# Two graph layers with cosine attention: SyncE requests the adjacency's next half tile ahead of the unit's stores

## The diff under test

In each attention unit SyncE first loads ahead the mirrored blocks, as before. Then it now waits for the sign pass and requests the next half tile of the adjacency, where this unit has one, and only then issues the unit's stores of diagonal tiles and exponentials and the load of own tiles. The packed words still go last. No transfer is added or left out, and no other engine's program changes.

```diff
@@ def traffic(s, c) @@
                     if (c, k) == (1, 1):
                         load_x(s)
                     load_ahead(s, c, k)
+                    for tile, r in halves_packed(s, c, k):
+                        if tile < NT - 1:
+                            next_adj(tile, r)
                     keep_own(s, c, k)
                     keep_exps(s, c, k)
                     n = unit_at(s, c, k) + UNITS - 2
                     if n < UPS * NS:
                         load_own(n // UPS, n % UPS // UNITS, n % UNITS)
-                    for tile, r in halves_packed(s, c, k):
-                        if tile < NT - 1:
-                            next_adj(tile, r)
                     for tile in tiles_finished(s, c, k):
                         move_words(tile)
```

## The computation

```python
# layer 0: N = 4096, D = 256
Wh = x @ W.T
sim = Wh @ Wh.T / (norms * norms.T + 1e-8)
alpha = softmax(where((adj > 0) | eye(N), sim, -inf), axis=1)
x = layernorm(x + alpha @ Wh)
# layer 1
deg = sum(adj > 0, axis=1)
agg = (adj > 0) @ x / maximum(deg, 1)
out = concat([x @ W_self + b_self, agg @ W_nb + b_nb]) @ W_comb + b_comb
x = layernorm(x + relu(out))
```

## Baseline

| what | value |
|---|---|
| time, median of 3 | 860.45 us (859.35 to 862.93) |
| profiled execution | 859.25 us, span 857.6 us |
| granted TensorE clock, mean | 0.998 |
| TensorE matmuls busy | 830.8 us (97%) |
| VectorE busy | 616.6 us (72%) |
| ScalarE busy | 338.8 us (40%) |
| stores of exponentials | 112 of 256 KB and 6 of 192 KB |
| adjacency half tiles | 64 of 1024 KB, 6.6 us from issue to landing |

### Its profile

The page is one execution under the profiler, slowest core; times in us unless marked ns, Lnnn a source line. Parts: engine busy times, 40 slices in busy tenths (PEclk is TensorE's granted clock), DMA queues, the critical chain, the costliest instruction groups (busy, mean ns, idle before and its releaser), DMA issues.

```text
span 857.6 us, 15070 instructions
## 1 busy us (share of the span) xinstructions
PE 830.8 (97%) x5830; PEld 577.0 (67%) x5830; DVE 616.6 (72%) x1721; ACT 338.8 (40%) x427; POOL 30.5 (4%) x44
## 2 busy tenths in 40 slices
PE   6889999999999999999999999999999999999995
PEld 5766666666677767777777788885555555555585
DVE  3889976796797788689788796997455555555565
ACT  4899787766665565554544122221000000000000
POOL 1110000000000000000000000000000000000000
PEclk9999999999999999999999999999999999999999
DMA  8855999898989999999999998860211111111000
GB/s 307 269 188 172 281 301 317 262 317 244 283 254 312 244 263 241 285 259 265 252 252 228 229 188 169 168 130 10 50 41 25 32 44 25 31 44 25 26 26 26
DMA packets 198471, 151.87 MB, mean 177 GB/s; under 512 B 159872, under 2 KB 175872, under 8 KB 190208
## 3 DMA queue, kind: packets, MB, share of 16 engines
q1 hardware_dynamic: 198128, 150.65, 65.8%
q10 hardware_dynamic: 272, 0.26, 0.1%
HBM read 76.94 MB, written 35.91 MB: 132 GB/s over the span
## 4 chain that ended last, share of the span: by engine, by line
issue 89%; DVE 4%; PE 3%; ACT 2%; POOL 1%; DMA 1%; POOLq 0%; DVEq 0%; ACTq 0%
PE ps L510 1%; DVE mask L966 1%; PE ps L499 1%; DVE values L1043 1%; DVE mask L961 1%; PE ps L524 1%; ACT similar L774 1%; ACT square_junk L765 1%; DMA Ph<-in_L_gnn_W_dram 1%; ACT edges L784 0%; DVE exps_split L1073 0%; DVE Ph L1101 0%; POOL rstd L472 0%; DVE Pl L1101 0%; DVE mask L995 0%
## 5 line engine op out<-in xcount | busy, mean ns | idle before, releaser
L625 PE MATMUL ps<-values,Ph 128*128 128x257 f16 x1024 | 279.0, 272 | 1.7 <-ACT sums L849 1.7
L627 PE MATMUL ps<-values,Ph 128*128 128x256 f16 x1024 | 280.0, 273 | 0.0
L629 PE MATMUL ps<-values,Pl 128*128 128x257 f16 x1024 | 278.3, 272 | 0.0
L672 PE MATMUL ps<-mask,values 128*128 128x512 f16 x896 | 195.7, 379 | 0.4 <-DVE mask L995 0.4
L582 PE MATMUL ps<-similar 128*128 128x512 f16 (+2 forms) x864 | 188.0, 366 | 2.7 <-DVE exps_split L1073 2.7
L995 DVE TENSOR_SCALAR mask<-words 128x512 uint16<-128x512 uint16 (+1 forms) x544 | 127.6, 278 | 50.5 <-PE ps L672 46.3
L672 PEld LDWEIGHTS ps<-mask,values 128*128 128x128 f16 x896 | 87.6, 98 | 103.6 <-DVE mask L995 0.9
L822 ACT ACTIVATE ps<-ps,exp_bias 128x1024 f32<-128x1024 f32 (+5 forms) x80 | 76.1, 951 | 161.1 <-PE ps L582 161.1
L582 PEld LDWEIGHTS ps<-similar 128*128 128x128 f16 x864 | 82.7, 98 | 80.7 <-DVE exps_split L1073 3.8
L784 ACT ACTIVATE edges<-adj_in,minus_half 128x2048 uint8<-128x2048 int32 x64 | 128.6, 2010 | 16.8 <-DMA adj_in<-in_adj_dram 16.8
L1073 DVE TENSOR_TENSOR exps_split<-ps,exps_split 128x1024 f16<-128x1024 f32 (+5 forms) x80 | 84.3, 1054 | 62.4 <-ACT exps_split L833 61.9
(11 more groups left out here) (113 smaller groups left out, 566.7 us busy)
## 6 DMA issues: line engine op xcount, KB each, us to landing
adj_in<-in_adj_dram SPq DMA_DIRECT2D x64, 1024.0 KB, 6.6
kept_exps<-exps_split SPq DMA_DIRECT2D x112, 256.0 KB, 3.8
X<-in_x_dram SPq DMA_DIRECT2D x8, 512.0 KB, 5.0
out_dram<-similar SPq DMA_DIRECT2D x7, 512.0 KB, 2.9
mirror_in<-kept_exps SPq DMA_TRANSPOSE x130, 4.2
exps_split<-in_x_dram SPq DMA_DIRECT2D x4, 512.0 KB, 4.2
mirror_in<-in_x_dram SPq DMA_DIRECT2D x4, 512.0 KB, 4.9
kept_exps<-exps_split SPq DMA_DIRECT2D x6, 192.0 KB, 2.8
```

The source lines that it names most:

```text
L625: nc.tensor.matmul(out_ps[:, t, 0:D + 1], hi, row[:, 0:D + 1], start=first and kk == 0, stop=False, skip_group_check=True)
L627: nc.tensor.matmul(out_ps[:, t, 0:D], hi, row[:, LOW:LOW + D], start=False, stop=False, skip_group_check=True)
L629: last = nc.tensor.matmul(out_ps[:, t, 0:D + 1], lo, row[:, 0:D + 1], start=False, stop=end and kk == 1, skip_group_check=True)
L672: last = nc.tensor.matmul(ps[:, k, :], x1s[:, ds(jb, 1), at:at + P].rearrange("p o n -> p (o n)"), mask16[:, b, :], start=first and b == 0 ...
```

## A guess before measuring

The prediction took TensorE, busy 97% from about 67 to 520 us, to bound the kernel. From 860.45 us it took about 0.5 for the requests and added about 0.5 for late stores: 860.4 us, range 857.5 to 864.5 us.

## On the chip

Run time went up by 3.7%.

| | us |
|---|---|
| before, median | 859.9 (858.63 to 862.93) |
| changed, median | 892.69 (886.65 to 899.27) |
| ratio | 1.0374, 95% interval 1.0336 to 1.0413 |
| profiled execution of the changed kernel | 895.53, span 893.9 |

The change costs 32.8 us, 3.7%. The forecast was 860.4 us, with 857.5 to 864.5 as its range.

A forecast was written before the change was run, and what follows sets the result against it.

The forecast's parts named there:

- TensorE sets the time and a better order can return at most 4 to 5 us: From about 67 to 520 us TensorE is busy 97%; a better SyncE order returns 4 to 5 us at most.
- ScalarE's wait for adjacency data is worth nothing: ScalarE waits 16.8 us in 8 times for adjacency data; removing it mostly lengthens its 158.7 us wait for similarity products.
- The stores start after the sign pass, about 3 us later: The store at 128.24 us would start after its unit's sign pass, at about 131.5 us, 3 us later.
- The cast needs the store landed, 3.8 us after issue: ScalarE's cast two units on, some 10 us later, needs the store landed, 3.8 us after issue.
- the term of about 0.5 us for late stores: Stores issued later, behind the sign pass, add about 0.5 us to the kernel's 860.45 us.
- The cast's wait grows to 20 to 30 us and ScalarE's slack takes it up: ScalarE's cast waits 13.2 us for stores; this grows to 20 to 30 us, absorbed by its slack on products.
- 158.7 us of slack: ScalarE's waits for similarity products, 158.7 us in all, expected to take up the cast's longer wait for stores.
- The strongest way to a slower end: the cast and the low half hold the product bank, giving 868 us: Late stores hold cast, low half, product bank; TensorE idles 0.5 us in some 15 units; 868 us, chance 0.13.

## Looking back

### Why the prediction was wrong

The main cause of the 32.8 us (859.9 to 892.69 us) is that the change lets a 1 MB read of the adjacency set off some 0.4 us ahead of the 256 KB stores of each unit that has a half tile to request. Stores right behind such a read landed 6.7 us after issue in the median, and they are 60 of 112 now; in the kernel before 3 were, and the median of all 112 stores went from 3.8 to 6.1 us. ScalarE's cast, which needs their buffer, waits 91.0 us and not 13.2. VectorE's low halves follow the cast, and with them the banks for TensorE's next products come free late, so TensorE, which sets the time, runs dry. With the same order of transfers, but the stores reading another tile and the cast waiting for none of them, the kernel took 862.69 us, 1.0034 times its kernel before. With only the wait for the sign pass moved ahead of the stores, and the read still behind them, it took 867.67 us, 1.0085 times. So the late issue by itself gives about 7 us, and the read ahead adds about 25 to it. With the read ahead but no wait for the unit's own sign pass it took 922.15 us, 1.0664 times; the half tiles came later as well there, so that is no clean price of the read.

Point by point:

- *TensorE sets the time and a better order can return at most 4 to 5 us.* Right. From 100 to 450 us it had 2.0 us of idle time.
- *ScalarE's wait for adjacency data is worth nothing.* Nothing speaks against it. It went from 16.8 us to none, and the kernel became slower; where the cast waited for no store it was 7.5 us, and the kernel took 862.69 us, still no less than the 859.26 of its kernel before.
- *The stores start after the sign pass, about 3 us later.* The direction was right, the size was that of a special unit. The 3 us were read from one in which ScalarE first waited 3.5 us for adjacency data (row below), a wait that is gone in the changed kernel. Without it the sign pass starts right behind the cast and runs beside the low half. In one turn of the changed kernel (cast at 121.77 us, sign pass at 122.67, low half from 122.81 to 124.03) the stores were issued at 125.18, 1.15 us after the low half. The move alone costs the 7 us named above.

```profile
129.39 2.00 ACT L784 ACTIVATE edges<-adj_in,minus_half 128x2048 uint8<-128x2048 int32 x1 [3.46 <-DMA adj_in<-in_adj_dram]
```

- *The cast needs the store landed, 3.8 us after issue.* This is the step that failed, and with it the term of about 0.5 us for late stores, in whose place 32.8 us were measured. The landing time of the order before was carried over into an order that puts a 1 MB read just ahead. It rose to 6.1 us in the median of all stores, and to 6.5 and 8.2 us for the two of that turn. The trace of before could have told: its two stores at 123.95 us, 0.6 us behind a read, landed after 6.1 and 6.2 us. How much is ahead matters: with a quarter of the read (256 KB) ahead the stores landed in 4.0 us and the kernel took 1.0184 times its kernel before.
- *The cast's wait grows to 20 to 30 us and ScalarE's slack takes it up.* That the slack takes it up failed by itself as well: with the wait for the sign pass alone the cast's wait grew to 20.1 us, as forecast, and the kernel took 7 us more, not 0.5. In the changed kernel the wait grew to 91.0 us. The 158.7 us of slack was a sum over a whole stage; the loop over one of the two buffers is what counts. In the kernel before the casts from 97.53 to 158.00 us are twelve steps, 10.1 us for two, and TensorE was busy nearly throughout; in the changed kernel those from 97.80 to 165.89 us are twelve as well, 11.3 us for two, and 12.15 us in the turn described. Twelve casts were already waiting for stores in the kernel before, 13.2 us in all, so the loop had little room.
- *The strongest way to a slower end: the cast and the low half hold the product bank, giving 868 us.* The chain was the right one, with 13% put on it, and the time fits the kernel that only waits (867.67 us). For the whole change its size was too small: it put 0.5 us of TensorE's idling on each of some 15 units. Measured were 17.9 us in 12 waits for low halves, 1.5 us each, further waits for the copied sums, and a loss of clock.

The clock is the last part. Here are windows of 10 us of the changed kernel, in the columns of the 50 us windows:

```profile
110.00:120.00 10.00, 8.38 (x53) 4.86 (x52) 5.94 (x13) 4.99 (x6) 0.00 (x0) 1.00 1.15 291
120.00:130.00 10.00, 8.44 (x67) 6.03 (x66) 6.82 (x12) 7.96 (x8) 0.00 (x0) 1.00 0.44 120
130.00:140.00 10.00, 7.53 (x41) 4.04 (x39) 5.44 (x13) 4.97 (x6) 0.00 (x0) 0.86 1.06 271
140.00:150.00 10.00, 10.00 (x70) 6.77 (x69) 6.55 (x15) 7.43 (x9) 0.00 (x0) 0.97 0.90 276
```

From 110 to 130 us TensorE was busy 8.4 us in 10. It then stood still for 2.47 us, up to 136.25, and the mean granted clock of 130 to 140 us is 0.86, a mixture of the levels 2.4 and 1.2 GHz; the kernel before was busy 10.00 of 10 at 1.00 there. From 100 to 450 us the mean clock is 0.97 and not 1.00. Its five falls come with the gaps of 2.47, 2.71, 2.29, 4.30 and 2.08 us; behind the gaps of 1.62, 1.56, 1.92 and 1.85 us in the same stretch it stayed at 1.00. So of the span's 36.3 us (857.6 to 893.9), 20.3 are more idle time in this window, and at most 10.5 (350 times 0.03) are clock. Some 2.4 us arose before the changed code ran: the first store of exponentials starts at 69.51 and not at 67.06 us, and the clock of the first 50 us was 0.93 and not 1.00 in this execution. The other 3 us are not accounted for.

The Trainium skill's page "TensorE: Matmul & The Clock Gate" (Part 1: The HAM clock gate) has the clock at half rate after idling and at full rate after sustained work. The windows above agree: the clock falls behind the longest of the gaps and is back at 0.97 as the engine fills.

What is still open: the 3 us (1.0034) that are left without the cast's wait. VectorE's wait for mirrored blocks grew there to 29.7 us (18.3 and 11.4, 8.5 before), and TensorE waited 5.5 us for masked halves from VectorE, which it did not before. That fits, but no run tested it. A third `exps_split` buffer, which would also cut the wait, was not tried.

### What to carry to other kernels

Before moving a prefetch ahead of a store, ask which of the two something waits for soonest. Here a large read just ahead of a small store made the store slow, and since the store frees one of two buffers, this came back as a wait in the compute chain. The landing time of a store hung on what was in flight beside it (2.9 us with no such read, 6.7 us right behind one), so a median must not be carried from one order of issues to another. Look first for transfers of the trace before that already stand in the new order. And slack is to be judged on the loop over the scarce buffer, not by an engine's sum of idle time: here 158.7 us of it did not absorb 78 us of new waits.

### What the runs showed of the hardware

- In the changed kernel a 256 KB store issued up to 1.5 us behind a 1 MB read landed in 6.7 us in the median (60 stores), and one issued with no such read in flight in 2.9 us (35 stores). Up to 1.5 us behind a read of 256 KB, which 768 KB followed behind the stores, it was 4.2 us (63 stores). The read barely gains from being first: 6.2 us and not 6.6.
- Which queue issued the read made next to no difference to the stores. From ScalarE's queue the stores landed in 6.0 us and the ratio was 1.037, from SyncE's 6.1 us and 1.0374. The Trainium skill's page "DMA: Bandwidth & Descriptors" (Issuing engines are not separate DMA queues) states that transfers started by different engines run on the same 16 DMA engines and interleave. The two runs agree.
- In one execution of the changed kernel TensorE stood still nine times for over 1 us between 100 and 450 us. The clock fell to its lower level with the five gaps of 2.08 to 4.30 us and not with the four of 1.56 to 1.92 us; the mean over this stretch was 0.97.
